# Upsampling by two 64-row products at a time, decays kept in PSUM for VectorE, and B and C issued a block ahead

## The diff under test

Four things are changed.

1. Upsampling: the upper half of the partitions, zeros before, gets the second half of the work. A second transfer puts the channels 48 to 95 of the image into partitions 64 to 127, and `up2` holds the upsampling matrix twice. Each matmul has 64 rows, and pairs of them stand in different row groups (and write different column groups or banks). A job of the columns is now emptied by four copies of 64 x 240 where one copy of 64 x 480 did it, with half as many jobs. The statistics are taken between the copies of the transposes.
2. Decays: for the chunks whose weighing is VectorE's (c even), ScalarE writes exp into the PSUM bank that it read, and VectorE reads it there. The next product into that bank then waits for VectorE's weighing instead of ScalarE's exp.
3. In the last blocks `bc` of a coming block is issued ahead of `cb` of the current one.
4. The barrier between images, and three clearings of padding on GpSimd, go; semaphores on the output's blocks take their place.

```diff
-NJOB = -(-C // PERBANK)
+CH = C // 2
+GH = GRID // 2
+NJOB = -(-CH // PERBANK)
...
+        up2 = sb("up2", GRID)
...
-        st_a3p = st_a.rearrange("p (h c) -> p h c", h=GRID)
+        st_a3p = st_a[:, 0:GH * C].rearrange("p (h c) -> p h c", h=GH)
...
-        def weigh_g(eng, c):
-            return eng.tensor_tensor(mk[:, c % WRING].rearrange("p (r t) -> p r t", r=R), ee[:, c % WRING].rearrange("p (r t) -> p r t", r=R),
+        def weigh_g(eng, c, decays):
+            return eng.tensor_tensor(mk[:, c % WRING].rearrange("p (r t) -> p r t", r=R), decays,
                                      gm3[:, c, :].unsqueeze(1).broadcast_to((128, R, Q)), ALU.mult)
...
         def up_columns(mine, evacuate, after={}):
             def read(n, j, b):
-                k = min(PERBANK, C - j * PERBANK)
-                evacuate(n, sta3[:, j * PERBANK:j * PERBANK + k, :], b[0:W, 0:k * GRID].rearrange("p (c h) -> p c h", c=k))
+                k = min(PERBANK, CH - j * PERBANK)
+                for g in range(2):
+                    for hh in range(2):
+                        c0 = CH * g + j * PERBANK
+                        evacuate(n, st_a3p[W * hh:W * hh + W, :, c0:c0 + k],
+                                 b[W * g:W * g + W, 0:k * GRID].rearrange("p (c h) -> p h c", c=k)[:, GH * hh:GH * hh + GH, :], g + hh == 2)
             jobs(0, NJOB, mine, read, after)
 
         def up_rows(mine, evacuate, after={}):
             def read(n, j, b):
-                k = min(PERBANK, GRID - j * PERBANK)
-                evacuate(n, xu3[:, j * PERBANK:j * PERBANK + k, :], b[0:C, 0:k * GRID].rearrange("p (h w) -> p h w", h=k))
-            jobs(NJOB, NJOB, mine, read, after)
+                i, hh = divmod(j, 2)
+                k = min(PERBANK, GH - i * PERBANK)
+                h0 = GH * hh + i * PERBANK
+                evacuate(n, xu3[:, h0:h0 + k, :], b[0:C, 0:k * GRID].rearrange("p (h w) -> p h w", h=k), True)
+            jobs(NJOB, 2 * NJOB, mine, read, after)
...
-                sp.dma_start(xs3, a["x"][n].rearrange("b h w c -> (b h) w c")).then_inc(x_in, 16)
+                x = a["x"][n].rearrange("b h w c -> (b h) w c")
+                sp.dma_start(xs3, x).then_inc(x_in, 16)
+                sp.dma_start(xs3p[H:2 * H, :, CH:C], x[:, :, CH:C]).then_inc(x2_in, 16)
 
             sp.dma_start(cst[:, :], a["consts"]).then_inc(const_in, 16)
+            for r in range(2):
+                sp.dma_start(up2[W * r:W * r + W, :], a["consts"][0:W, CONST_AT["up"][0]:CONST_AT["up"][1]]).then_inc(const_in, 16)
...
                 pe.wait_ge(x_in, img * 16 + 16)
+                if img:
+                    pe.wait_ge(fin_done, (img - 1) * NBLK + 2 * FINPART)
...
-                    apart(pe)
-                resample(C, PERBANK, lambda b, k, c: mm(
-                    b[0:W, k * GRID:(k + 1) * GRID], xs3p[:, :, c], K["up"], start=True, stop=True))
+                pe.wait_ge(x2_in, img * 16 + 16)
+                if img:
+                    pe.wait_ge(fin_done, img * NBLK)
+                for j in range(NJOB):
+                    n = job[0]
+                    if n >= NBANK:
+                        drained(n - NBANK)
+                        apart(pe)
+                    b = bank[2 + n % NBANK]
+                    for k, c in enumerate(range(j * PERBANK, min(CH, (j + 1) * PERBANK))):
+                        for g in range(2):
+                            half = slice(W * g, W * g + W)
+                            i = mm(b[half, k * GRID:(k + 1) * GRID], xs3p[half, :, CH * g + c], up2[half, :],
+                                   start=True, stop=True, skip_group_check=True)
+                    i.then_inc(job_ready, 1)
+                    job[0] += 1
                 all_drained()
                 if img == 0:
                     fold()
 
-                pe.wait_ge(st_padded, img + 1)
                 apart(pe)
-                resample(GRID, PERBANK, lambda b, k, h: mm(
-                    b[0:C, k * GRID:(k + 1) * GRID], st_a3p[:, h, :], K["up"], start=True, stop=True),
-                    before={9: lambda: group_means(0), 17: lambda: shifts(0, shift_hidden)})
+                for j in range(NJOB):
+                    if j == 2:
+                        group_means(0)
+                    if j == 6:
+                        shifts(0, shift_hidden)
+                    n = job[0]
+                    for hh in range(2):
+                        drained(n + hh - NBANK)
+                    apart(pe)
+                    for k, h in enumerate(range(j * PERBANK, min(GH, (j + 1) * PERBANK))):
+                        for hh in range(2):
+                            half = slice(W * hh, W * hh + W)
+                            i = mm(bank[2 + (n + hh) % NBANK][0:C, k * GRID:(k + 1) * GRID], st_a3p[half, h, :], up2[half, :],
+                                   start=True, stop=True, skip_group_check=True)
+                    i.then_inc(job_ready, 2)
+                    job[0] += 2
...
-                    if o == 1:
-                        for b in range(NEXTG, NEXTBC):
-                            cb(o, b)
-                    for b in range(EARLY, NC // CB):
-                        bc(o, b)
-                        if b == SUMS:
+                    behind = (EARLY, NEXTG)[o]
+                    if o == 0:
+                        bc(o, EARLY)
+                    for b in range(behind, NC // CB):
+                        ahead = b + (1, EARLY - NEXTG)[o]
+                        if ahead < NC // CB:
+                            bc(o, ahead)
+                        if b == SUMS - o:
...
-                        reuse(pe, e_ready, n0, c, 2)
+                        if c >= 2:
+                            if on_pool(o, c - 2):
+                                pe.wait_ge(e_ready, n0 + (c - 1))
+                            else:
+                                weighed(pe, img, o, c - 2)
...
-                ph.end()
...
                     def decay(c):
                         act.wait_ge(d_ready, n0 + (c + 1))
-                        if c >= WRING:
-                            weighed(act, img, o, c - WRING)
-                        ac(ee[:, c % WRING, :].rearrange("p (r t) -> p r t", r=R), bank[2 + c % 2][:, 0:R * Q].rearrange("p (t r) -> p r t", r=R), ACT.Exp).then_inc(e_ready, 1)
+                        d = bank[2 + c % 2][:, 0:R * Q]
+                        if on_pool(o, c):
+                            if c >= WRING:
+                                weighed(act, img, o, c - WRING)
+                            ac(ee[:, c % WRING, :].rearrange("p (r t) -> p r t", r=R), d.rearrange("p (t r) -> p r t", r=R), ACT.Exp).then_inc(e_ready, 1)
+                        else:
+                            ac(d, d, ACT.Exp).then_inc(e_ready, 1)
...
-            nc.gpsimd.memset(xs[W:128, :], 0.0).then_inc(xs_padded, 1)
             for img in range(images):
-                apart(pool)
-                nc.gpsimd.memset(st_a[W:128 if img == 0 else C, :], 0.0).then_inc(st_padded, 1)
                 if img == 0:
 
-                    pool.wait_ge(st_padded, 1)
+                    nc.gpsimd.memset(xs3p[C:128, :, 0:CH], 0.0)
+                    nc.gpsimd.memset(st_a[C:128, GH * C:], 0.0)
...
-
-
-                apart(pool)
-                nc.gpsimd.memset(xs[W:C, :], 0.0)
-                ph.end()
...
+                    if j >= 3:
+                        dve.wait_ge(tr_act, img * 4 + (j - 1) // 2)
+                        dve.wait_ge(tr_dve, img * 4 + (j - 1) // 2)
+                        for k in (j - 3, j - 2):
+                            stats(k)
 
 
                 dve.wait_ge(tr_act, img * 4 + 4)
                 dve.wait_ge(tr_dve, img * 4 + 4)
-                after = {2 * j + 1: (lambda j=j: stats(j)) for j in range(7)}
+                stats(6)
+                moments(stats(7))
+                after = {}
                 if img == 0:
-
-                    for k, j in enumerate((NJOB - 6, NJOB - 4, NJOB - 2, NJOB - 1)):
-                        after[j] = (lambda k=k: scale_weights(k))
+                    after = {2 * k: (lambda k=k: scale_weights(k)) for k in range(KH + 1)}
                 up_columns(1, evacuate, after)
-                i = stats(7)
-                moments(i)
                 if img == 0:
                     keep_fold()
-                up_rows(1, evacuate, {10: lambda: variance(0), 14: scale_w1, 18: bias_layer0})
+                up_rows(1, evacuate, {6: lambda: variance(0), 10: scale_w1, 14: bias_layer0})
...
-                        weigh_g(v, c).then_inc(m_dve, 1)
+                        weigh_g(v, c, bank[2 + c % 2][:, 0:R * Q].rearrange("p (t r) -> p r t", r=R)).then_inc(m_dve, 1)
...
```

## The program it belongs to

```python
x = x + L0(_gn(x))      # _gn: group norm over 32 groups of 3 channels
x = x + L1(_gn(x))
# L0, x is (16, 64, 64, 96)
xu = irfft2(rfft2(zero_stuffed(x)) * 4 * mask)      # twice the size; here two products with a 64 x 96 matrix, to a 96 x 96 grid
h = xu @ W1.T + b1
h = coef[:, 0] + coef[:, 1] * h + coef[:, 2] * h * h
out = lowpass(h @ W2.T + b2)[::2, ::2]
# L1
xi = silu(depthwise_conv3x3(x @ w_in) + b_conv)       # 192 channels
xs = rows, columns, and both reversed (4 directions)
dt, B, C = xs @ x_proj_weight.T                       # 6, 16, 16 columns a direction
decay = exp(softplus(dt + dtb) * As)
h = decay * h + (dt * u) * B ; y = h . C              # scan over 4096 tokens
out = layernorm(y merged + u * Ds) @ w_out
```

## Where the time went without the edit

| | before |
|---|---|
| time, median of 3 | 1418.72 us |
| profiled execution: its time / span in the trace | 1421.99 / 1420.2 us |
| spans of the 8 cores | 1408.8 to 1420.2 us |
| PE busy | 1286.2 us (91%) |
| VectorE busy | 858.5 us (60%) |
| ScalarE busy | 662.3 us (47%) |
| GpSimd busy | 433.9 us (31%) |
| the chain that ended last | PE 72%, VectorE 18%, issue 5% |

### Its profile

The page is one execution under the profiler, slowest core; times in us unless marked ns, Lnnn a source line. Parts: engine busy times, 40 slices in busy tenths (PEclk is TensorE's granted clock), DMA queues, the critical chain, the costliest instruction groups (busy, mean ns, idle before and its releaser), DMA issues.

```text
span 1420.2 us, 45873 instructions; the slowest of 8 cores (1408.8 to 1420.2 us)
## 1 busy us (share of the span) xinstructions
PE 1286.2 (91%) x19976; PEld 926.3 (65%) x19976; DVE 858.5 (60%) x1338; ACT 662.3 (47%) x1506; POOL 433.9 (31%) x665
## 2 busy tenths in 40 slices
PE   4999999988989988879989999999898999888897
PEld 4977873455557954547988778534555588545587
DVE  2522247959872269994553122598699523999664
ACT  2344314446664446664333443145466544566451
POOL 7000000006664116565220000000276640456650
PEclk9999999999999999999979999999999999999998
DMA  5000000001000010010010000000100000100001
GB/s 85 2 1 1 1 1 0 1 2 26 4 4 2 3 24 3 4 38 12 13 34 2 1 1 1 0 0 1 25 4 4 3 3 2 25 4 4 3 3 46
DMA packets 25734, 13.86 MB, mean 10 GB/s; under 512 B 24704, under 2 KB 25280, under 8 KB 25408
## 3 DMA queue, kind: packets, MB, share of 16 engines
q1 hardware_dynamic: 24336, 10.62, 3.7%
q10 hardware_dynamic: 1200, 0.30, 0.2%
HBM read 4.57 MB, written 3.15 MB: 5 GB/s over the span
## 4 chain that ended last, share of the span: by engine, by line
PE 72%; DVE 18%; issue 5%; ACT 2%; DMA 1%; DVEq 1%; ACTq 0%; SPq 0%; PEldq 0%
PE bank L919 9%; PE bank L668 7%; PE bank L656 7%; PE bank L902 5%; DVE r L1501 4%; PE bank L716 4%; PE bank L862 4%; PE bank L827 4%; DVE arena L1406 4%; PE bank L744 3%; PE bank L758 3%; PE bank L636 3%; PE bank L848 3%; DVE arena L1527 3%; PE bank L810 3%
## 5 line engine op out<-in xcount | busy, mean ns | idle before, releaser
L1234 POOL TENSOR_TENSOR arena<-wsuf,arena 128x96 f32<-128x96 f32 x256 | 123.4, 500 | 398.5 <-DVEq L345 398.5
L1501 DVE TENSOR_TENSOR r<-a,tri 128x768 f16<-128x768 f16 x256 | 225.1, 880 | 0.8 <-PE bank L827 0.7
L384 POOL TENSOR_TENSOR arena<-arena 128x384 f32<-128x384 f32 x128 | 149.0, 1164 | 131.6 <-ACT arena L1136 119.3
L1136 ACT ACTIVATE arena<-bank 128x384 f32<-128x384 f32 x256 | 125.7, 491 | 130.3 <-PE bank L827 129.5
L827 PE MATMUL bank<-r,after 128*128 128x384 f16 x512 | 130.5, 338 | 37.5 <-DVE r L1501 36.1
L1234 POOL TENSOR_TENSOR arena<-ecum,arena 128x96 f32<-128x96 f32 x256 | 118.2, 493 | 105.6 <-PE bank L902 93.7
L1063 ACT ACTIVATE arena<-arena 96x256 f32<-96x256 f32 x256 | 135.6, 531 | 2.7 <-DVEq L345 2.7
L1550 DVE TENSOR_TENSOR arena<-arena,bank 96x512 f32<-96x512 f32 x64 | 63.9, 998 | 120.3 <-PE bank L919 120.0
L1385 DVE COPY arena<-bank 96x384 f32<-96x384 f32 x48 | 39.3, 818 | 157.4 <-PE bank L668 157.4
L1015 ACT ACTIVATE arena<-bank,bias 128x384 f32<-128x384 f32 x144 | 83.3, 581 | 107.5 <-PE bank L656 104.3
L1406 DVE SCALAR_TENSOR_TENSOR arena<-arena,wconv 96x1024 f32<-96x1024 f32 x88 | 112.2, 1280 | 26.4 <-ACT arena L1041 23.9
(11 more groups left out here) (166 smaller groups left out, 2065.4 us busy)
## 6 DMA issues: line engine op xcount, KB each, us to landing
arena<-dec SPq DMA_DIRECT2D x4, 780.0 KB, 6.8
arena<-in_x SPq DMA_DIRECT2D x2, 1536.0 KB, 12.7
out<-arena SPq DMA_DIRECT2D x8, 384.0 KB, 3.1
cst<-in_consts SPq DMA_DIRECT2D x1, 483.0 KB, 6.2
wbc<-in_wbc SPq DMA_DIRECT2D x1, 192.0 KB, 5.8
arena<-in_W2T ACTq DMA_DIRECT2D x1, 144.0 KB, 7.9
arena<-in_W ACTq DMA_DIRECT2D x1, 144.0 KB, 14.2
w1t<-in_W1T SPq DMA_DIRECT2D x1, 144.0 KB, 14.5
```

The lines of the kernel that those rows point to most:

```text
L384: return eng.tensor_tensor(mk[:, c % WRING].rearrange("p (r t) -> p r t", r=R), ee[:, c % WRING].rearrange("p (r t) -> p r t", r=R), gm3[: ...
L1234: return tt(own_rows(c), rc(weight)[:, c, :].rearrange("p (g r) -> p g r", g=HALF).unsqueeze(3).broadcast_to((128, HALF, RH, N)), tok3[:, ...
L1501: v.tensor_tensor(r16[:, c % 2].rearrange("p k (t r) -> p k t r", r=R), a16[:, :, R * c:R * c + R].unsqueeze(2).broadcast_to((128, 2, Q, R ...
```

## Timing with the edit

Faster: a run takes 3.3% less time than it did.

The kernel takes 1374.0 us (median, 1370.05 to 1390.73) beside 1420.69 us for the kernel before (1416.87 to 1422.75). The ratio is 0.9665, 95% interval 0.9626 to 0.9704. The execution of 1390.73 us, where one core stood out at a lower clock, counts in the median but not in the ratio.

The account below looks back on a forecast made before the run. TensorE was taken to bound both halves of the upsampling, and VectorE to be full in the column order's loops. The terms 16 + 12 - 4 + 6 + 6 + 3 = 39 us less led from 1418.7 to 1380 us (1362 to 1400).

Parts of the forecast that it names:

- the upsampling in sum: Upsampling of both images: 16 us saved in the rows, 12 in the columns, about 4 given back.
- the barrier: Between images: without it the first transposes run under the last normalisation, 3 us less, once.
- the loops: Column order's loops over chunks: decays in PSUM shorten VectorE's weighing from 643 to about 550 ns, about 6 us on the path.
- the order of B and C: B and C a block ahead remove PE's 0.83 us wait for ScalarE's copy: about 6 us less at the most.
- the rows: Upsampling's rows: streaming of 96 columns dominates 94 ns a record; pairs save nearly half, 8 to 9 us an image.
- the columns: Upsampling's columns, 120 ns a record: 0 to 10 us saved an image, 6 taken, so 12 in all.
- The loading of weights, strided by channel, is the limit, and it may not run in pairs.: Upsampling's columns: doubt whether pairing helps their 120 ns a record; hence 0 to 10 us an image, 6 taken.
- the costs of extra copies, statistics and transfers: Upsampling: four short copies a job, statistics between the transposes' copies and x's second transfer give back about 4 us.
- The rival: Column order's chunks: holding the bank stalls PE 0.4 us at each of 128, pairs don't overlap; about 1440 us, slower at 0.03.

## Looking back

### Why the prediction was right, and where its terms were wrong

The forecast was 1380 us (1362 to 1400), 39 us less than before; measured were 1374.0 us and a ratio of 0.9665 (0.9626 to 0.9704). Side and range hold. Of its terms, those for the upsampling in sum and for the barrier were right in size; the loops gave three times what was forecast and the order of B and C nothing, and these two errors cancelled in part, as did too much for the rows and too little for the columns. That the total came so near is in part luck.

- **Main cause: 64-row matmuls in two row groups side by side.** At 2.4 GHz the matmul records of the columns' upsampling come every 55.6 ns instead of 111.7 and the rows' every 42.9 instead of 86.4, half of before. Each of them uses 64 of TensorE's 128 rows, a row group, and two in turn use both. The stages around the upsampling became shorter by 10.6 us in the first image and 15.3 in the second, 26 of some 47. Issuing the same matmuls in groups of five of one row group instead of alternately cost 30 us (1403.98 us), in part by more time at 1.2 GHz. Matmuls over 64 rows in one row group alone, in the kernel before, gained nothing a record at 1.2 GHz, the only level that they were seen at, and the kernel took 1472.2 us against 1423.0. The upsampling's part was not run by itself; its 26 us are read from the stages of the trace. The Trainium skill, "TensorEngine Tiling (Array Packing)", section "Key Properties", says that different tiles can execute weight loads and matmuls in parallel; the halving of both distances agrees.
- **"The loading of weights, strided by channel, is the limit, and it may not run in pairs."** This doubt about the columns failed. Their records halved as exactly as the rows'. The forecast took 6 us an image for the columns; the second image gave 10.6, the first 6.4 (4.3 less, in unrounded numbers). There PE idled 4.3 us behind the columns, as VectorE, which empties the banks, had waited until 30.1 us for weights: their transfers now follow the second copy of x, and the scaling that needs them had been moved forward. For the costs of extra copies, statistics and transfers the forecast had 4 us; the transposes' 0.5 and 1.3, the hidden layer's 1.1 and those 4.3 are 7.2. The rows, forecast at 8 us an image, gave 5.9 and 6.0: their records halved, but some of them (3.6 us in the first image, 1.6 in the second) ran at 1.2 GHz, where a record of the pairs takes 81 ns. Net, 24 us were forecast and 26 measured.
- **Decays in PSUM: 6 us on the path.** The mechanism was right as far as it went, but the larger part of the gain was not in it, and the term was three times too small. Alone, this part took the kernel from 1420.4 to 1401.6 us (0.9864). The forecast counted only the weighing (VectorE's product of the decays with G), 643 to about 550 ns, and measured were 542. It left out the neighbour in VectorE's queue, `spread_a`, the product that prepares a chunk's decays. Its operands are all in SBUF, it ends 0.41 us after a GpSimd product inside which it started, and it fell from 891 to 636 ns in the column order's loop, 64 times a loop. VectorE was busy for 106.3 of 107 us there before, so this shows in the time, 7.3 and 9.9 us a loop; in the row order, where VectorE was not full, the loops moved by under 1 us. The wait that the change adds was forecast to cost nothing; alone it cost 0.24% (1.0005 to 1.0043). PE's idle time before the decays' products fell even so, from 16.2 us in the first image's loop to 10.7; what rose was the time at the lower granted clock, from 10 and 8 us in the two loops to 27 and 23. That this is the cost is argued, not shown. The Trainium skill, "SBUF — State Buffer", section "Who interferes with whom", says that a VectorE instruction with two SBUF inputs contends with a GpSimd instruction that reads SBUF, and one with at most one SBUF input, outside the two-port modes, does not. The trace agrees: behind the same wait the weighing took up to 1335 ns from SBUF and 564 at most from PSUM.
- **B and C a block ahead: 6 us less.** This step failed. It looked at PE's idle time of 0.83 us before each G and not at the order in VectorE's queue. In both images together the row order's stages became 9.4 us shorter and the column order's 9.3 longer. There VectorE masks the earlier G, now later, ahead of the softplus and the copies of C; the softplus' second step came 5.57 us after ScalarE's exp instead of 2.78, and PE was at the lower clock for 7.1 and 6.5 us instead of 0.7 and 0.1. With the old order in the column order alone the kernel took 1364.2 us (0.9601).
- **No barrier between the images: 3 us.** Right in size, by the trace, as no run tried it alone: the first image's output projection took 3.6 us less, and the transposes behind it took 1.3 us more, of which 0.5 us are also found in the first image.

The rival, that a bank held until VectorE has weighed stalls PE by 0.4 us a chunk, did not come. In one loop of the column order, with 32 such chunks, PE idled 10.3 us for the weighing where the wait was added with the decays in SBUF (0.32 us each) and 4.3 us with them in PSUM (0.13 us each), but this took the place of the 15.9 us that it had idled for `spread_a` ahead of the same products.

### What to carry to other kernels

Where a matmul uses 64 of 128 rows, put the other half of the work into the other rows and issue the two in turn: here the same number of matmuls then took half the time, and with the rows merely left out TensorE did not even rise to its full clock. When GpSimd shares a loop with VectorE, price every VectorE instruction with two SBUF operands by when it starts relative to GpSimd's, and move one operand to PSUM where ScalarE can leave it there. When work is issued earlier on one engine, go through the queues of the engines that serve it in the same order, since one reordered queue among several in-order ones can cost in one stage what it gives in another. And read the granted clock beside every wait: two of the costs here, the wait alone and the new order in the column order, came with more time at the lower clock.

### What the runs showed of the hardware that was not expected

- TensorE at 1.2 GHz took 160 to 162 ns a record for 96-column fp32 matmuls with 64 rows and 161 to 165 with 128, so at this level rows didn't count. But with 64 rows in one row group the granted clock stayed at 0.50 through the 67 us of the second image's upsampling (32.3 + 34.4), while with 128 rows, half of them zeros, and with pairs it rose to 1.00 within the columns. The four upsampling stages of this kernel took 48 us more (9.3 + 15.5 + 7.6 + 15.9), nearly all of the 49 us that it lost. What keeps the clock low there is open.
- Five matmuls of one row group and then five of another still overlapped: at 1.2 GHz 108.5 ns a record, where pairs took 80.0 and one row group alone 160.2; at 2.4 GHz 74.5, where pairs took 55.6 and the 128-row matmuls of the kernel before 111.7. How far PE reaches ahead was not tried.
- An instruction of VectorE held by GpSimd finished 0.41 us after GpSimd's end, less than the 0.54 us that it takes in the open, so part of its own time passes while it is held. It was so on every core (412 to 417 ns in eight of ten cases).
- A granted clock of 1.00 in the profile at the start of a run can be the mere want of a record: the spacing of equal matmuls (160 ns, as later at 0.50) tells which level it was.
